# Low halves made by TensorE and ScalarE in PSUM instead of by GpSimd

## The chip, the cores and the metric

One Trainium2 chip, all 8 of its cores. Each core runs the same program on its own 4 of the 32 sequences. The metric is the device time of the slowest core in microseconds. Engines are named as in the profile: PE (TensorE), ACT (ScalarE), DVE (VectorE), POOL (GpSimd), SP (SyncE, which here only issues DMAs).

## What is computed

For each of 32 sequences: a layer norm of the tokens `x`, an alignment of the context to them by dynamic time warping, an add, a second layer norm and a mixture of 8 routed experts and 1 shared one. Cut to what matters:

```python
def _pairwise_euclidean(a, b): ...            # sqrt(max(aa + bb - 2ab, 0))
def _dtw_cost(D): ...                         # R[i,j] = D[i,j] + min(R[i-1,j], R[i,j-1], R[i-1,j-1])
def _backtrack(R, T1, T2): ...                # argmin step from the end to (0, 0)
expanded = zeros.at[j_idx].add(small[i_idx] * valid)     # rows of ctx summed along the path
...
x = x + tanh(g_xattn[0]) * xattn(ctx_1024, layernorm(x))
n = layernorm(x)
shared = silu(n @ sW1 + sb1) @ sW2 + sb2
activation = sqrt(softplus(n @ routing_W.T + expert_bias))       # top 2 of 8
hdn = silu(n @ rW1[e] + rb1[e]);  y = hdn @ rW2[e] + rb2[e]
x = x + tanh(g_ffn[0]) * (shared + sum_e combine[e] * y[e])
```

Shapes: x and ctx (32, 128, 256), rW1 (8, 256, 128), rW2 (8, 128, 256), all float32.

## The kernel before

A core's time has four parts, in this order.

**Start.** Loads, statistics, transposes, squared distances by PE, roots by ACT (L507) into `Dst`, and DMAs that skew `Dst` into `Dall`. DVE begins the forward pass when these DMAs have landed.

**Forward pass.** DVE runs 70 diagonal steps (L1186, L1192, L1195), and for each pair of steps one comparison each for `run_min` (L1149) and `LF` (L1154), and from step 6 on one scan `RL` (L1163, function `runs`). ACT turns each `LF` into `run_add` (L559, `run_steps(m)`, m from 0 to 34). `runs(m)` waits for `run_steps(m)`: DVE runs behind its own comparison by some two pairs, which is all that ACT may be late. In the same loop over m ACT has a list of pieces `prep`, one set behind each `run_steps`, and from m = 8 on a table evacuation every second m (L568, `tables(g)`). PE makes table g from RL by 8 matmuls (L850, L851). Behind the last scans DVE finds the best crossing and waits for the first half of table 15.

**Walk.** 63 dependent DVE steps of the same kind (L1248, one input in PSUM, `far_iota`, one in SBUF, `table`), with three small operations between them (L1238, L1242, L1243 `colpos`). It leaves the path in `VH`.

**Tail.** PE transposes the result (L929), DVE and ACT make masks, PE multiplies the masks with context rows and with the products made in advance, then routing, hidden layers and the second products.

In the shade of the forward pass and the walk stands work that needs no path. To keep float32 accuracy in float16 matmuls, each operand is split in a high half (a cast to float16) and a rest (value minus high half, cast to float16), and a product is three matmuls: high·high, high·rest, rest·high (`products`, L869 to L871). The operands so split are the tokens `xTs`, the turned and centred context `cTs`, `w1`, `w2`, the routing weights, context rows `cts`, the bias rows, and `made`: the first products of tokens and of context with w1, in 24 chunks of 128x384 (4 batches x 3 trios of experts, for both). ACT makes high halves, POOL makes every rest by `low` (L393: a subtraction of two SBUF operands). For a chunk: PE makes it in one of 4 PSUM banks (`first_products`), ACT copies it to `chunk_f` (`evacuate_chunk`, L655 or L657), ACT casts that (`chunk_high`, L661), POOL subtracts. Chunks 0 to 5 fall in the forward pass (`FIRST` = 7 to `FINAL` = 12 of the tables), 6 to 23 in the walk. Each engine runs its program in the order written, so a wait in it holds everything behind it. Before each of tables 13 to 15 PE has 3 idle-work matmuls (`raise_clock(3)`, L769), and near the walk's end 9 more. PE reaches L929 only after the last chunk, 48 small routing products (8 columns wide, `ro_ps`), 4 float32 matmuls of the tokens (L919) and those 9.

Of the kernel before, what the change touches and what calls it, by code (L numbers as in the profile page):

```python
# [5 lines left out]
ALU = mybir.AluOpType  # L6
# [7 lines left out]
P = 128  # L14
# [11 lines left out]
FIRST = 7  # L26
FINAL = 12
# [3 lines left out]
def build_kernel(nc, x, ctx_in, g_xattn, g_ffn, routing_W, expert_bias, sW1, sb1, sW2, sb2,  # L31
# [23 lines left out]
    with ctx:  # L55
# [3 lines left out]
        def sem(name):  # L59
# [7 lines left out]
        cen = sb("cen", [P, KT, P])  # L67
        cTs = sb("cTs", [P, 2, KT, B, P], F16)
# [8 lines left out]
        chunk_f = sb("chunk_f", [P, 3, TRIO * H])  # L77
# [167 lines left out]
        WHOLE = KT * NE * H  # L245
        w1flat = w1f[:, :, :, :].rearrange("p k e h -> p (k e h)")
# [5 lines left out]
        HALVES = [slice(0, WHOLE // 2), slice(WHOLE // 2, WHOLE)]  # L252
# [10 lines left out]
        pCen = [bank[i][:, :].rearrange("p (k n) -> p k n", k=B) for i in range(KT)]  # L263
        pChunk = [bank[k][:, 0:TRIO * H] for k in range(RING)]
# [13 lines left out]

        CHUNKS = B * (NE // TRIO)
        BIAS_AT = (2 * CHUNKS - 10, 2 * CHUNKS - 4)  # L280

        def chunk(n, part):

            kind, k, trio = n // CHUNKS, n % CHUNKS // (NE // TRIO), n % (NE // TRIO)
            return made[:, kind, part, k, TRIO * trio:TRIO * trio + TRIO, :].rearrange("p e h -> p (e h)")
# [48 lines left out]
        def _(pool):  # L334
# [82 lines left out]
            for i in range(KT):  # L417
                pool.wait_ge(turnh_r, i + 1)
                low(cTs[:, 1, i, :, :], turned[:, i, :, :], cTs[:, 0, i, :, :]).then_inc(turnl_r, 1)

# [13 lines left out]

            for k, part in enumerate(HALVES):
                pool.wait_ge(w1h_r, k + 1)
                low(w1lo[:, part], w1flat[:, part], w1hi[:, part]).then_inc(w1l_r, 1)
            pool.wait_ge(rwF_r, 4)
            low(rwT[:, 1, :, :], rwF[:, :, :], rwT[:, 0, :, :]).then_inc(rwl_r, 1)
            pool.wait_ge(w2h_r, 4)  # L440
            low(w2lo, w2flat, w2hi).then_inc(w2l_r, 1)
            for n in range(2 * CHUNKS):
                pool.wait_ge(ch_hi, n + 1)
                low(chunk(n, 1), chunk_f[:, n % 3, :], chunk(n, 0)).then_inc(ch_lo, 1)
                if n == CHUNKS + 2:
                    pool.wait_ge(cth_r, 2)
                    low(cts[:, 1, :, :].rearrange("p b d -> p (b d)"), ctmp,
                        cts[:, 0, :, :].rearrange("p b d -> p (b d)")).then_inc(ctl_r, 1)
# [967 lines left out]
```

## Time and profile before

| | us |
|---|---|
| runs (3), slowest core | 150.71, 151.60, 151.91; median 151.6 |
| profiled execution, its own time | 150.23 |
| its slowest core (core 2), span of the trace | 148.4 |
| the other cores' spans | 145.7 to 148.3 |
| busy PE / DVE / ACT / POOL | 95.8 / 115.7 / 93.1 / 74.3 |
| chain by engine | DVE 63%, PE 14%, DMA 8% |

The span runs from the core's first instruction to its last; the execution's own time adds 1.8 us around it. Busy times overlap, so they say which engine is full on the average, not what ends the run. The chain is the sequence of instructions and waits that ended last. The granted clock is the share of full speed that TensorE was given: 1.00 is 2.4 GHz, 0.50 is 1.2 GHz.

### The profile page before, as it was taken

How to read it: one execution, taken by the hardware profiler on the slowest of the kernel's cores; microseconds unless marked ns; L12 is line 12 of the kernel's file. 1: busy time of each engine (PE TensorE's matmuls, PEld its weight loads, DVE VectorE, ACT ScalarE, POOL GpSimd, SP SyncE). 2: the span in 40 equal slices, each digit the busy share in tenths (PEclk: the TensorE clock that was granted, in tenths of full speed). 3: DMA queues.
4: the chain of work that ended last, by engine and by line, in shares of the span. 5: the costliest groups of instructions: out<-in, count | busy, mean ns of one | idle time of the engine just before them, and what ended most of it. 6: DMA issues, size and time to landing. Idle time of an engine off the chain costs nothing.

```text
span 148.4 us, 2826 instructions; the slowest of 8 cores (145.7 to 148.4 us)
## 1 busy us (share of the span) xinstructions
PE 95.8 (65%) x768; PEld 70.7 (48%) x768; DVE 115.7 (78%) x719; ACT 93.1 (63%) x225; POOL 74.3 (50%) x111
## 2 busy tenths in 40 slices
PE   4889900005250246709864899996958999899970
PEld 4679300004140144406443856553737898576760
DVE  5685400899999999999999679999997869887230
ACT  3467994296499099226645498994882667695500
POOL 6560598325589500942243009779992335375620
PEclk9999975555555555675899599989999999999997
DMA  4699131000000000000000000000000000000005
GB/s 126 194 271 294 42 55 29 0 0 4 2 0 0 0 2 0 0 0 0 7 0 0 0 2 0 7 0 0 0 9 0 4 0 4 0 0 4 0 0 141
DMA packets 6843, 4.45 MB, mean 30 GB/s; under 512 B 1738, under 2 KB 6812, under 8 KB 6828
## 3 DMA queue, kind: packets, MB, share of 16 engines
q1 hardware_dynamic: 6556, 4.07, 10.3%
q10 hardware_dynamic: 144, 0.13, 0.4%
q0 software_dynamic: 128, 0.07, 0.3%
q8 instruction: 6, 0.10, 0.3%
q14 instruction: 9, 0.07, 0.2%
HBM read 3.44 MB, written 0.52 MB: 27 GB/s over the span
## 4 chain that ended last, share of the span: by engine, by line
DVE 63%; PE 14%; DMA 8%; issue 4%; ACT 4%; SPq 2%; POOL 2%; DVEq 0%; ACTq 0%
DVE junk L1248 15%; DVE arena L1186 12%; PE bank L990 8%; DVE RL L1163 6%; DVE arena L1195 5%; DMA Dall<-Dst 5%; DVE arena L1192 4%; DVE run_min L1149 3%; ACT Dst L507 3%; DVE run_min L1171 3%; DVE LF L1154 3%; DMA xt<-x 3%; SPq L290 1%; DVE colpos L1243 1%; PE bank L1003 1%
## 5 line engine op out<-in xcount | busy, mean ns | idle before, releaser
L393 POOL TENSOR_TENSOR made<-chunk_f,made 128x384 f16<-128x384 f32 x24 | 21.6, 914 | 22.7 <-ACT made L661 22.7
L1186 DVE TENSOR_TENSOR arena<-arena 128x32 f32<-128x32 f32 x70 | 22.7, 325 | 9.6 <-DMA Dall<-Dst 9.6
L850 PE MATMUL bank<-RL,spreadM 128*128 128x128 f16 x64 | 13.8, 289 | 24.2 <-DVE RL L1163 24.0
L1248 DVE SCALAR_TENSOR_TENSOR junk<-bank,VH,table 128x128 f32<-128x128 f32 x63 | 22.1, 351 | 3.5 <-ACT table L568 1.3
L559 ACT ACTIVATE run_add<-LF 128x64 f16<-128x64 f16 x35 | 8.8, 253 | 22.6 <-DVE LF L1154 22.5
L850 PEld LDWEIGHTS bank<-RL,spreadM 128*128 128x128 f16 x64 | 8.1, 130 | 28.5 <-DVE RL L1163 28.3
L1192 DVE TENSOR_TENSOR_SCAN arena<-arena,Dall 128x33 f32<-128x33 f32 x70 | 15.0, 215 | 0.0
L393 POOL TENSOR_TENSOR Dall<-xnT,Dall 128x512 f16<-128x512 f32 x9 | 10.4, 1159 | 8.1 <-ACT Dall L746 6.7
L851 PE MATMUL bank<-RL,spreadM 128*128 128x128 f16 x64 | 14.0, 293 | 0.0
L769 PE MATMUL bank<-ident,ones 128*128 128x128 f32 x62 | 10.7, 325 | 4.0 <-POOL ones L344 2.2
L990 PE MATMUL bank<-w,Dall 128*128 128x256 f16 x108 | 13.0, 273 | 0.2 <-POOL Dall L393 0.2
L661 ACT CAST made<-chunk_f 128x384 f16<-128x384 f32 x24 | 12.1, 508 | 0.0
L1163 DVE TENSOR_TENSOR_SCAN RL<-run_add,run_min 128x66 f16<-128x66 f16 x35 | 11.9, 340 | 0.1
L769 PEld LDWEIGHTS bank<-ident,ones 128*128 128x128 f32 x62 | 9.5, 232 | 4.5 <-ACT lgs L704 2.2
L990 PEld LDWEIGHTS bank<-w,Dall 128*128 128x128 f16 x108 | 10.0, 98 | 2.7 <-issue 1.3
L568 ACT ACTIVATE table<-bank 128x512 f16<-128x512 f32 (+1 forms) x17 | 9.4, 558 | 2.0 <-PE bank L851 2.0
L1195 DVE STREAM_SHUFFLE arena<-arena 128x1 f32<-128x1 f32 x68 | 9.9, 146 | 0.0
L869 PE MATMUL bank<-w,xTs 128*128 128x384 f16 x24 | 9.3, 388 | 0.0
L869 PE MATMUL bank<-w,cTs 128*128 128x384 f16 x24 | 8.1, 336 | 1.9 <-ACT chunk_f L657 1.9
L861 PE MATMUL bank<-wpart,ones 128*128 128x4 f32 x2 | 0.6, 366 | 13.5 <-ACT made L615 13.5
L870 PE MATMUL bank<-w,xTs 128*128 128x384 f16 x24 | 9.1, 378 | 0.0
L393 POOL TENSOR_TENSOR w<-w2f,w 128x2304 f16<-128x2304 f32 x1 | 4.5, 4548 | 8.9 <-ACT w L631 8.9
(279 smaller groups left out, 313.8 us busy)
## 6 DMA issues: line engine op xcount, KB each, us to landing
w1f<-L_ffn_rW SPq DMA_DIRECT2D x2, 512.0 KB, 7.3
w2f<-L_ffn_rW SPq DMA_DIRECT2D x1, 1024.0 KB
xt<-x SPq DMA_DIRECT2D x4, 128.0 KB, 3.5
out<-sq SPq DMA_DIRECT2D x2, 256.0 KB, 3.2
ct<-ctx SPq DMA_DIRECT2D x3, 128.0 KB, 4.1
Dall<-Dst SPq DMA_DIRECT2D x6, 35.0 KB
ct<-ctx ACTq DMA_DIRECT2D x1, 128.0 KB, 2.8
w1f<-L_ffn_sW SPq DMA_DIRECT2D x1, 128.0 KB, 4.9
```

The lines of the kernel that those rows point to most:

```text
L393: return nc.gpsimd.tensor_tensor(o, whole, high, ALU.subtract)
L661: nc.scalar.copy(chunk(n, 0), chunk_f[:, n % 3, :]).then_inc(ch_hi, 1)
L769: nc.tensor.matmul(o, ones[:, :], ident[:, :], start=True, stop=True)
L850: nc.tensor.matmul(pTab[g % 3][:, q, :], spreadM[:, 0, q, :], RL[:, rows, 0:W], start=True, stop=False)
L851: mm = nc.tensor.matmul(pTab[g % 3][:, q, :], spreadM[:, 1, q, :], RL[:, rows, 1:W + 1], start=False, stop=True)
L869: nc.tensor.matmul(o, lhsT(0, i), rhs(0, i), start=(i == 0), stop=False)
L990: mm = nc.tensor.matmul(pY[k], halves[:, s % 3, a, S * k:S * k + S], w2[:, b, (s - 1) % NE, :], start=(s == 0 and k % 2 == 0 and (a, b) == ...
L1163: nc.vector.tensor_tensor_scan(RL[:, rows, :].rearrange("p t w -> p (t w)"), run_add[:, rows, :].rearrange("p t w -> p (t w)"), run_min[:, ...
L1186: nc.vector.tensor_tensor(M[:, t, 1:W + 1], R[:, t, 1:W + 1], R[:, t, 0:W], ALU.min).then_inc(mrow, 1)
L1192: nc.vector.tensor_tensor_scan(R[:, t + 1, :], M[:, t, :], Dall[:, :, t], BIG, ALU.min, ALU.add).then_inc(costs, 1)
L1195: nc.vector.stream_shuffle(M[:, t + 1, 0:1], R[:, t, W:W + 1], shift[1]).then_inc(mrow, 1)
L1248: nc.vector.scalar_tensor_tensor(out=junk[:, :], in0=far_iota, scalar=VH[:, i + 1:i + 2], in1=table[:, i, :], op0=ALU.is_le, op1=ALU.mult, ...
```

## The change

- **Rests in PSUM.** A new list `ITEMS` of 33: 2 of tokens (128x512), 2 of context, 5 blocks of w1 (four of 512 columns, one of 256), 24 chunks. Each has one of 4 PSUM banks in turn. PE (or, for w1, ACT) fills the bank; ACT casts it to the high half; PE adds minus the high half to the same bank by one float16 matmul with `less_identh` (`take_high`); ACT casts the bank again to the rest (`leave_rest`). POOL has no part in it. `chunk_f` is gone.
- **Tokens** are no longer copied from `xnT`: ACT scales `xn` by `xs` (`centred`, 4 x 128x256, waiting for `vs_r` from POOL), PE turns them by float32 matmuls. So chunks and logits need no scale afterwards, and the copies of the routing sums are 2 instead of 5.
- **Context**: PE multiplies with `cen_scaled`, which ACT makes at m = 4; the float32 matmuls move from the start into the forward pass.
- **w1**: scaled twice by ACT, once into PSUM (`fill`), once into the high half (`w1_high`).
- **Order on ACT**: two token items are made between the roots and `run_steps(0)`. From m = 6 on, one entry of `pieces` behind each `run_steps`; tables from m = 9. After table 15: biases, context rows, w2 (scaled and cast, both halves), and then the 38 entries that are left, from (`leave_rest`, chunk item 13).
- **Order on PE**: context items between `pSum` and `tables(0)`; `take_high` of w1 blocks 4 to 8 right behind tables 0, 1, 3, 4, 6; two chunks behind table 7; then one `take_high` and one `fill` behind tables 8 to 12. No `raise_clock` before the last tables.
- **POOL** subtracts only routing weights, bias rows, context rows (`cts`) and w2, the last two in the walk.

```diff
@@ POOL
-            pool.wait_ge(xh_r, 1)
-            low(xTs[:, 1, :, :], xnT[:, 0, :, :], xTs[:, 0, :, :]).then_inc(xl_r, 1)
...
-            for k, part in enumerate(HALVES):
-                pool.wait_ge(w1h_r, k + 1)
-                low(w1lo[:, part], w1flat[:, part], w1hi[:, part]).then_inc(w1l_r, 1)
             pool.wait_ge(rwF_r, 4)
             low(rwT[:, 1, :, :], rwF[:, :, :], rwT[:, 0, :, :]).then_inc(rwl_r, 1)
-            pool.wait_ge(w2h_r, 4)
+            pool.wait_ge(b_part, 1)
+            low(b2rest[:, :], b2[:, :], b2part[:, 0, :]).then_inc(b_part, 1)
+            pool.wait_ge(cth_r, 1)
+            low(cts[:, 1, :, :], ct[:, :, :], cts[:, 0, :, :]).then_inc(ctl_r, 1)
+            pool.wait_ge(w2h_r, 2)
             low(w2lo, w2flat, w2hi).then_inc(w2l_r, 1)
-            for n in range(2 * CHUNKS):
-                pool.wait_ge(ch_hi, n + 1)
-                low(chunk(n, 1), chunk_f[:, n % 3, :], chunk(n, 0)).then_inc(ch_lo, 1)
...
@@ ACT
+            def centred(b):
+                if b == 0:
+                    act.wait_ge(vs_r, 1)
+                    act.wait_ge(sq_r, B)
+                nc.scalar.mul(xc[:, b, :], xn[:, b, :], xs[:, b:b + 1]).then_inc(xc_r, 1)
+            def fill(n):
+                act.wait_ge(rest_r, n - RING + 1)
+                act.wait_ge(wscale_r, 3)
+                nc.scalar.mul(item_bank(n), w1flat[:, BLOCKS[ITEMS[n][1]]], wscale[:, 0:1]).then_inc(fill_r, 1)
+            def w1_high(n):
+                nc.scalar.mul(item_half(n, 0), w1flat[:, BLOCKS[ITEMS[n][1]]], wscale[:, 0:1]).then_inc(high_r, 1)
+            def leave_high(n):
+                act.wait_ge(fill_ps, n + 1 - (len(BLOCKS) if n >= FIRST_CHUNK else 0))
+                nc.scalar.copy(item_half(n, 0), item_bank(n)).then_inc(high_r, 1)
+            def leave_rest(n):
+                act.wait_ge(rest_ps, n + 1)
+                nc.scalar.copy(item_half(n, 1), item_bank(n)).then_inc(rest_r, 1)
...
-            first_prep()
+            squares_total()
+            weight_squares(0, w1flat[:, HALVES[0]], 0, 0)()
+            weight_squares(1, w1flat[:, HALVES[1]], 1, 0)()
+            for b in range(B):
+                centred(b)
             nc.scalar.preload_act_table_set("silu_and_others")
+            leave_high(0)
+            leave_high(1)
+            leave_rest(0)
+            leave_rest(1)
...
+            LEAVE = 6
+            pieces = [(leave_high, 2), (leave_high, 3), (leave_rest, 2), (fill, 4), (w1_high, 4), (leave_rest, 3)]
+            for n in range(5, FIRST_CHUNK):
+                pieces += [(fill, n), (w1_high, n), (leave_rest, n - 1)]
+            pieces += [(leave_rest, FIRST_CHUNK - 1), (leave_high, FIRST_CHUNK)]
+            for n in range(FIRST_CHUNK + 1, NITEMS):
+                pieces += [(leave_high, n), (leave_rest, n - 1)]
+            pieces += [(leave_rest, NITEMS - 1)]
...
             for m in range(NPAIR):
                 run_steps(m)
...
+                if m >= LEAVE:
+                    leave(m - LEAVE)
                 if m >= FIRST_TABLE and (m - FIRST_TABLE) % 2 == 0:
+                    tables((m - FIRST_TABLE) // 2)
...
+            biases()
             bias_part(0)()
+            context_rows()
+            second_weights()
+            bias_part(1)()
+            for at in range(NPAIR - LEAVE, len(pieces)):
+                leave(at)
+                if at == NPAIR - LEAVE + 16:
+                    bias_part(2)()
             nc.scalar.preload_act_table_set("natural_log_exp_and_others")
@@ PE
+            def take_high(n):
+                pe.wait_ge(high_r, n + 1)
+                if ITEMS[n][0] == "w1":
+                    pe.wait_ge(fill_r, ITEMS[n][1] + 1)
+                nc.tensor.matmul(item_bank(n), less_identh[:, :], item_half(n, 0), start=False, stop=True,
+                                 skip_group_check=True).then_inc(rest_ps, 1)
+            fill(0)
+            fill(1)
+            take_high(0)
+            take_high(1)
...
+            fill(2)
+            fill(3)
+            take_high(2)
+            take_high(3)
+            W1_AFTER = {0: 4, 1: 5, 3: 6, 4: 7, 6: 8}
+            IN_LOOP = 12
+            for g in range(NTAB):
                 tables(g)
+                if g in W1_AFTER:
+                    take_high(W1_AFTER[g])
+                if g == 7:
+                    fill(FIRST_CHUNK)
+                    fill(FIRST_CHUNK + 1)
+                if 8 <= g <= IN_LOOP:
+                    take_high(g + 1)
+                    fill(g + 3)
+            for n in range(IN_LOOP + 4, NITEMS):
+                take_high(n - 2)
+                fill(n)
+            take_high(NITEMS - 2)
+            take_high(NITEMS - 1)
```

PE's `fill(n)` waits for `rest_r` of item n - 4 (the bank is free), for tokens for `xc_r`, for context for `cens_r` and at the first for `wsum_r` 8 (`all_squares`, m = 5, since that sum lies in the same bank); chunk 0 waits until all nine items ahead of it are at rest.

## Rows read from the trace of the kernel before

**Rows 1.** The page, chain that ended last, shares of the span by line

```profile
DVE junk L1248 15%; DVE arena L1186 12%; PE bank L990 8%; DVE RL L1163 6%; DVE arena L1195 5%; DMA Dall<-Dst 5%; DVE arena L1192 4%; DVE run_min L1149 3%; ACT Dst L507 3%; DVE run_min L1171 3%; DVE LF L1154 3%; DMA xt<-x 3%; SPq L290 1%; DVE colpos L1243 1%; PE bank L1003 1%
```

**Rows 2.** Timeline of DVE in the forward pass: start us, us, engine, line

```profile
29.81 0.29 DVE L1163 TENSOR_TENSOR_SCAN RL<-run_add,run_min 128x66 f16<-128x66 f16 x1
...
34.44 0.28 DVE L1163 TENSOR_TENSOR_SCAN RL<-run_add,run_min 128x66 f16<-128x66 f16 x1
...
45.60 2.39 DVE L1163 TENSOR_TENSOR_SCAN RL<-run_add,run_min 128x66 f16<-128x66 f16 x1
...
59.34 4.51 DVE L1186 TENSOR_TENSOR arena<-arena 128x32 f32<-128x32 f32 x1
...
65.35 0.89 DVE L1186 TENSOR_TENSOR arena<-arena 128x32 f32<-128x32 f32 x1
```

**Rows 3.** Timeline of POOL: start us, us, engine, line

```profile
28.23 0.23 POOL L400 TENSOR_SCALAR ctot<-ctot 128x1 f32<-128x1 f32 x1 [2.68 <-ACT wjunk L574]
...
30.00 0.25 POOL L405 TENSOR_TENSOR xs<-xs,vs 128x4 f32<-128x4 f32 x1
...
45.48 4.69 POOL L393 TENSOR_TENSOR w<-w1f,w 128x1152 f16<-128x1152 f32 x2
```

**Rows 4.** Timeline of DVE, end of the forward pass and the walk

```profile
79.93 0.29 DVE L1163 TENSOR_TENSOR_SCAN RL<-run_add,run_min 128x66 f16<-128x66 f16 x1
...
83.04 0.30 DVE L1163 TENSOR_TENSOR_SCAN RL<-run_add,run_min 128x66 f16<-128x66 f16 x1
...
85.83 0.35 DVE L1248 SCALAR_TENSOR_TENSOR junk<-bank,VH,table 128x128 f32<-128x128 f32 x1 [1.33 <-ACT table L568]
...
100.07 2.23 DVE L1243 TENSOR_SCALAR colpos<-iotaS,lower 128x128 f32<-128x128 f32 x1
```

**Rows 5.** Timeline of ACT: start us, us, engine, line

```profile
22.00 1.70 ACT L549 ACTIVATE spreadM<-ident 128x128 f16<-128x128 f32 x8
...
29.72 0.26 ACT L559 ACTIVATE run_add<-LF 128x64 f16<-128x64 f16 x1 [0.64 <-DVE LF L1154]
...
34.80 0.16 ACT L620 COPY wsum<-bank 128x4 f32<-128x4 f32 x1 [0.96 <-PE bank L862]
...
85.34 0.66 ACT L568 ACTIVATE table<-bank 128x256 f16<-128x256 f32 x2 [1.26 <-PE bank L851]
...
93.86 1.15 ACT L596 ACTIVATE sq<-ct,gated_scale 128x1024 f32<-128x1024 f32 x1
...
96.29 0.46 ACT L657 COPY chunk_f<-bank 128x384 f32<-128x384 f32 x1
...
97.06 0.48 ACT L657 COPY chunk_f<-bank 128x384 f32<-128x384 f32 x1
```

**Rows 6.** Timeline of PE: start us, us, engine, line

```profile
14.62 3.68 PE L840 MATMUL bank<-cT,cen 128*128 128x512 f32 x8
...
86.11 0.33 PE L871 MATMUL bank<-w,xTs 128*128 128x384 f16 x1
...
87.09 0.33 PE L871 MATMUL bank<-w,xTs 128*128 128x384 f16 x1
...
105.67 0.17 PE L869 MATMUL bank<-rwT,xTs 128*128 128x8 f16 x1
...
106.88 1.97 PE L919 MATMUL bank<-xt,ct 128*128 128x256 f32 x8
...
110.70 2.27 PE L769 MATMUL bank<-ident,ones 128*128 128x128 f32 x18 [1.84 <-ACT lgs L704]
113.70 0.41 PE L929 MATMUL bank<-ident,VD 128*128 128x128 f32 x2 [0.73 <-DVE VD L1253]
```

**Rows 7.** Stretches: busy us (x) of PE, PEld, DVE, ACT, POOL, granted clock, DMA

```profile
20.60:61.60 41.00, 12.66 (x85) 9.38 (x86) 35.15 (x294) 27.14 (x73) 21.70 (x34) 0.50 0.03 5
...
82.10:85.50 3.40, 3.40 (x24) 3.17 (x25) 2.15 (x10) 1.38 (x4) 0.00 (x0) 0.50 0.00 0
...
95.70:99.80 4.10, 3.55 (x19) 1.78 (x18) 3.78 (x24) 4.10 (x11) 2.38 (x3) 0.81 0.01 2
```

More of the change, by code:

```diff
@@ L279, in build_kernel, with item_bank, item_half @@
         CHUNKS = B * (NE // TRIO)
[L280 to L285, printed above, removed]
+        BLOCKS = [slice(n, min(n + 512, WHOLE)) for n in range(0, WHOLE, 512)]
+        ITEMS = ([("token", h) for h in range(2)] + [("context", i) for i in range(KT)]
+                 + [("w1", n) for n in range(len(BLOCKS))] + [("chunk", n) for n in range(2 * CHUNKS)])
+        FIRST_CHUNK = ITEMS.index(("chunk", 0))
+        NITEMS = len(ITEMS)
+        def item_bank(n):
+            kind, at = ITEMS[n]
+            width = {"chunk": TRIO * H}.get(kind, 512)
+            if kind == "w1":
+                width = BLOCKS[at].stop - BLOCKS[at].start
+            return bank[n % RING][:, 0:width]
+        def item_half(n, part):
+            kind, at = ITEMS[n]
+            if kind == "token":
+                return xTs[:, part, 2 * at:2 * at + 2, :].rearrange("p b d -> p (b d)")
+            if kind == "context":
+                return cTs[:, part, at, :, :].rearrange("p b n -> p (b n)")
+            if kind == "w1":
+                return (w1lo if part else w1hi)[:, BLOCKS[at]]
+            made_of, k, trio = at // CHUNKS, at % CHUNKS // (NE // TRIO), at % (NE // TRIO)
+            return made[:, made_of, part, k, TRIO * trio:TRIO * trio + TRIO, :].rearrange("p e h -> p (e h)")
         def send(eng, b, side, done):
@@ new lines, in operand, with fill @@
+            def operand(kind, k):
+                if kind:
+                    return lambda part, i: cTs[:, part, i, k, :]
+                return lambda part, i: xTs[:, part, k, P * i:P * i + P]
+            def fill(n):
+                kind, at = ITEMS[n]
+                o = item_bank(n)
+                if n >= RING:
+                    pe.wait_ge(rest_r, n - RING + 1)
+                if kind == "token":
+                    pe.wait_ge(xc_r, 2 * at + 2)
+                    if at == 0:
+                        pe.wait_ge(xnT_r, 2)
+                        pe.wait_ge(xnT2_r, 2)
+                    for b in (2 * at, 2 * at + 1):
+                        for i in range(KT):
+                            mm = nc.tensor.matmul(o[:, DM * (b % 2) + P * i:DM * (b % 2) + P * i + P],
+                                                  xc[:, b, P * i:P * i + P], ident[:, :],
+                                                  start=(b % 2 == 0 and i == 0), stop=False, skip_group_check=True)
+                elif kind == "context":
+                    pe.wait_ge(cens_r, 1)
+                    if at == 0:
+                        pe.wait_ge(wsum_r, 8)
+                    for j in range(KT):
+                        mm = nc.tensor.matmul(o, cen_scaled[:, (at + j) % 2, :], cT[:, :, P * j:P * j + P],
+                                              start=(j == 0), stop=(j == KT - 1))
+                elif kind == "chunk":
+                    if at == 0:
+                        pe.wait_ge(rest_r, FIRST_CHUNK)
+                    made_of, k, trio = at // CHUNKS, at % CHUNKS // (NE // TRIO), at % (NE // TRIO)
+                    mm = products(o, operand(made_of, k), lambda part, i: w1[:, part, i, TRIO * trio:TRIO * trio + TRIO, :])
+                mm.then_inc(fill_ps, 1)
@@ L924, in _ @@
                 raise_clock(3, bank[4][:, 0:P])
[L926 removed]
+            pe.wait_ge(rest_r, NITEMS)
+            pe.wait_ge(ctl_r, 1)
             pe.wait_ge(vd_r, 1)
```

235 lines of the change are left out of this document (78 added, 157 removed).

## The prediction

> **What bounds the kernel now.** The page's chain comes first [rows 1]: the walk (L1248) has 15% of the span, and the rest of it is mostly DVE's forward pass. So DVE sets the time up to the end of the walk, and every microsecond of ACT, PE and POOL there is free until DVE or the transposes behind the walk (L929) wait for it. The timeline of DVE then shows what the forward pass loses [rows 2]. From 29.81 to 34.44 four pairs of steps pass undisturbed, 1.158 us a pair. Thirty-one pairs from 29.81 would end at 65.7; scan 31 starts at 79.93 [rows 4]. So 14.2 us are lost, and they lie where POOL subtracts: one scan takes 2.39 us just behind the start of POOL's 4.69 us on w1 [rows 2, 3], a 32-column minimum takes 4.51 us, and others of that kind 0.89. The walk, with one input in PSUM, shows no such stretch; only `colpos` does, with 2.23 us [rows 4]. The timelines of ACT and PE [rows 5, 6] and the granted clock [rows 7] give the prices below.
>
> **What goes.** No long subtraction is left in the forward pass: up to 14.2 us. Where `colpos` meets no subtraction, 2 us more of the walk go. The GPSIMD Engine Reference of the Trainium skill (Specifications) says that POOL's SBUF interfaces are shared with VectorE and collide with its two-input and two-port instructions; by that alone, the change would gain these 16 us whole. What follows is what ACT and PE give back, in times of the trace of before.
>
> **Start of the forward pass.** `centred` waits for `vs_r`. POOL's work for it takes 2.0 us (28.23 to 30.25) [rows 3] and can start when POOL has made its constants, at about 23.5: 25.5. Four 256-column multiplications at about 0.35 (the 1024-column one is 1.15 [rows 5]): the first two are there at 26.25, all at 26.9. PE turns an item by four float32 matmuls. Nine of these took 2.27 us at full clock [rows 6], 0.25 each, so 0.5 at the 0.50 that is granted here [rows 7], less the overlap: 1.85 an item. Items 0 and 1 stand at 28.2 and 30.0. Two casts, two `take_high`, two casts of about 0.5 each, in turn between ACT and PE: 31.7. `spreadM` takes 1.6, `far_iota` 0.15 [rows 5]: `run_steps(0)` at 33.5, and scan 0 at 33.8 in place of 29.81. **Lost: 3.9 us.** This wait is new; before, ACT sat idle here.
>
> **Context items.** From `run_steps(1)`, ACT's pieces up to the sum of squares took 34.80 - 29.72 = 5.1 us almost back to back [rows 5], so `all_squares` is at 38.9. Only then may PE fill item 2: two float32 matmuls of 512 columns. Four took 3.68 us at full clock [rows 6], so an item costs 1.8, or 3.5 at half. I take half at first: 42.1 and 44.0. ACT sits in `leave_high(2)` and `leave_high(3)` with `run_steps(7)` and `(8)` behind them; DVE wanted these at 41.9 and a pair later. **Lost: 1.85 us.**
>
> **Tables with `take_high` ahead of them.** ACT's `w1_high` at m = 10, 13, 19 releases a `take_high` (0.43 us at half clock: 512 columns, against (87.09 - 86.11)/6 = 0.163 for 384 at full [rows 6]), and the table stands behind it: 1024 columns, 0.87 at half, 0.2 until ACT sees it, 0.5 to evacuate. The next `run_steps` comes 2 us late against a slack of some two pairs, of which pieces and evacuations take most. Going through m by m, DVE loses about 0.65, 1.15 and 1.2 us: **3.0 us**.
>
> **The first two chunks.** Table 8 waits on PE behind two chunks, which can't start before w1 is at rest (m = 24): 12 x 0.163 = 2.0 us at full clock, 3.9 at half, and the table. **Lost: 0.6 to 2.9 us, taken 2.6**, since PE is little busy before and was granted 0.50 under such a load [rows 7]. Later chunks fit in two pairs (2.3 us).
>
> Sum: 65.7 + 3.9 + 1.85 + 3.0 + 2.6 = 77.0 for scan 31. From there to the walk took 5.9 us [rows 4]; 0.6 was a subtraction and 1.0 the three extra matmuls ahead of table 15, so 4.25. **The walk starts at 81.3 instead of 85.83: 4.6 us gained.**
>
> **The queue beside the walk.** Let W be the walk's start. Before, L929 started at 113.70 = W + 27.9, right behind the walk [rows 6]. Now 16 fills (items 17 to 32) are left behind the wait for `leave_high(15)`, and ahead of that ACT has the end of table 15 and the biases (0.95), context rows (1.15 and about 1.0 for 1024 columns [rows 5]: 2.1) and w2 (twice 1152 columns, scaled and cast, 2.35 each half: 4.7), one bias (0.3), `leave_rest(13)` and `leave_high(15)`: **W + 8.75**. PE has filled its four banks by W + 1 and is idle until then. Then 16 fills and as many `take_high`, seven matmuls each: 7 x 0.163 = 1.14 us a chunk at full clock, 2.28 at half. ACT needs only 97.06 - 96.29 = 0.77 for a pair of its pieces [rows 5], so **PE is the bound**. At 82.1 to 85.5 PE was busy throughout at a granted 0.50, and had full clock only after [rows 7]; I take 4.5 us at half (2 chunks) and 14 at full, 16.0: W + 29.3. The last item goes through ACT once more: W + 30.1. Then, in PE's order, the 48 small products 1.2 (105.67 to 106.88), the tokens 1.95, the nine extra matmuls 2.2 [rows 6]: **L929 at W + 35.4**, while the walk is over at W + 25.4 (`colpos` no longer waits) and DVE waits ten microseconds. That is 7.5 later than before, counted from W. POOL's w2 rest (4.6 us) is done by W + 12.5, beside the walk.
>
> **Tail.** Two copies for five and no wait for the last subtraction: nothing, they stand ahead of L929.
>
> **Total.** -4.6 + 7.5 = **+2.9 us** on the profiled execution: span 148.4 to 151.3, its own time 150.2 to 153.1. That execution lies 1.4 us under the median of its runs, so I put the same difference on the median: 151.6 + 2.9 = **154.5 us**.
>
> **Rivals.**
> - **A, the gain wins.** The waits at m = 12 to 20 are absorbed and the clock is full when the first chunks come: scan 31 at about 72, W = 76.2, 9.6 gained; the queue then costs 5.1 to 7.5. Result 147 to 149.5. For it: the slack of two pairs, and 2.3 to 4 us of my losses rest on the half clock. Against: 0.50 was granted from 20.6 to 61.6 with 12.66 us of PE work in 41 [rows 7]. Chance 0.22.
> - **B, the gains and the queue cancel**, each a little to one side: 150 to 153. Chance 0.20.
> - **C, the queue isn't the bound:** L929 follows the walk at W + 25.4: -4.6 - 2.5 = 144.5. It would need PE to be done with chunks by W + 19, which 18.2 us of matmuls at full clock from W + 8.75 exclude, unless ACT comes much earlier. Chance 0.03.
> - **D, a lower clock in the queue.** A core had 0.81 from 95.7 to 99.8 after 10 us of dense chunks [rows 7]. If the 16 chunks meet that for their second half, 8 x 1.14 x 0.23 = 2.1 us more, for the whole 3.7: 156.5 to 158.5. Chance 0.15. TensorE: Matmul & The Clock Gate (The HAM clock gate, the warning on the peak-current limiter) in the Trainium skill says that a die whose cores run dense matmuls together is held at such a reduced rate while the load lasts; by it, D would be the rule, and the row shows it for 4 us only.
>
> My own case has 0.40. Faster by over 1% (about what a measurement of this kernel can tell from none): A and C, 0.25. Slower by over 1%: mine and D with part of B, 0.58. Range: from 148 (most of A) to 159 (D, with PE's start at half clock a little longer).
>
> **What would show it.** Right: no DVE instruction of the forward pass over 1 us that is busy, but idle gaps ahead of L1163 released by ACT `run_add`, the first of some 4 us; w2's subtraction beside L1248 without a longer step; and DVE idle some 10 us between `VD` and `hiC`, released by PE, with L929 behind L919 and L769. Wrong: if L929 starts within 2 us of the walk's end, the queue was mis-sized; if the walk starts before 78, the forward losses were; if chunks beside the walk come 0.8 us apart, ACT was the bound.

## The result, and the profile after

The changed kernel takes 157.34 us (median of 5 runs, 155.80 to 158.15), the kernel before, run beside it, 151.47 us (150.71 to 151.91). The ratio is 1.037, with a 95% interval from 1.032 to 1.042: **slower**, by 5.9 us (the ratio is of the executions in which neither die ran slower than the other). Forecast were 154.5 us, with 148 to 159 as range, and slower as the likeliest sign. The profiled execution of after took 155.8 us, against 150.2 before: 5.6 us more, where the sum said 2.9.

The page of after, for its slowest core (core 5): the rows of busy time, the granted clock in 40 slices, the chain that ended last by engine and the start of it by line.

```profile
span 154.0 us, 2860 instructions; the slowest of 8 cores (150.4 to 154.0 us)
...
PE 105.3 (68%) x799; PEld 78.1 (51%) x799; DVE 100.1 (65%) x720; ACT 97.6 (63%) x241; POOL 44.1 (29%) x82
...
PEclk9965555555559955555999975899999999999999
...
PE 47%; ACT 19%; DVE 16%; POOL 6%; issue 5%; DMA 3%; SPq 1%; DVEq 0%; POOLq 0%
```

The kernel before ended on a chain led by DVE's walk and scans [rows 1]; now PE has 47% of it and DVE 16%. DVE's idle time shows where it waits for others. From section 5 of the same page (busy us, mean ns of one, then idle us ahead of the group and what ended it):

```profile
L1291 DVE SCALAR_TENSOR_TENSOR junk<-bank,VH,table 128x128 f32<-128x128 f32 x63 | 22.1, 351 | 2.7 <-ACT table L592 0.5
L1206 DVE TENSOR_TENSOR_SCAN RL<-run_add,run_min 128x66 f16<-128x66 f16 x35 | 10.0, 287 | 14.8 <-ACT run_add L583 14.6
...
L1229 DVE TENSOR_TENSOR arena<-arena 128x32 f32<-128x32 f32 x70 | 12.8, 183 | 4.9 <-DMA Dall<-Dst 4.9
```

L1206 is the scan that was L1163. None of its 35 is stretched (mean 287 ns), and the 32-column minima have a mean of 183 ns, where single ones had taken 0.89 and 4.51 us [rows 2]. Instead the scans wait 14.6 us for ACT's `run_add`. The change took out what it set out to take out, and got idle time in its place. DVE's timeline of core 5 has these waits in brackets, in order of time:

```profile
37.69 0.30 DVE L1206 TENSOR_TENSOR_SCAN RL<-run_add,run_min 128x66 f16<-128x66 f16 x1 [7.51 <-ACT run_add L583]
...
47.46 0.29 DVE L1206 TENSOR_TENSOR_SCAN RL<-run_add,run_min 128x66 f16<-128x66 f16 x1 [1.61 <-ACT run_add L583]
...
49.18 0.30 DVE L1206 TENSOR_TENSOR_SCAN RL<-run_add,run_min 128x66 f16<-128x66 f16 x1 [0.47 <-ACT run_add L583]
...
54.08 0.30 DVE L1206 TENSOR_TENSOR_SCAN RL<-run_add,run_min 128x66 f16<-128x66 f16 x1 [0.18 <-ACT run_add L583]
...
57.73 0.30 DVE L1206 TENSOR_TENSOR_SCAN RL<-run_add,run_min 128x66 f16<-128x66 f16 x1 [1.25 <-ACT run_add L583]
...
66.16 0.30 DVE L1206 TENSOR_TENSOR_SCAN RL<-run_add,run_min 128x66 f16<-128x66 f16 x1 [1.26 <-ACT run_add L583]
...
75.52 0.29 DVE L1206 TENSOR_TENSOR_SCAN RL<-run_add,run_min 128x66 f16<-128x66 f16 x1 [2.35 <-ACT run_add L583]
...
111.36 0.29 DVE L1296 COPY VD<-VH 128x256 f32<-128x256 f32 x1
120.65 0.35 DVE L1301 COPY hiC<-bank 64x4 f32<-64x4 f32 x2 [9.00 <-PE bank L973]
```

Every wait that the prediction named is there: the start, the two context items (47.46 and 49.18), three tables, the first two chunks (75.52) and the 9 us behind the walk. The walk begins at 86.21, where it began at 85.83 before [rows 4]: the forward pass, freed of POOL, has gained nothing on this core. On six others it begins at 82.6 to 84.3. What stands ahead of the last wait is PE's queue. Three places of PE's timeline on core 5:

```profile
94.67 0.50 PE L900 MATMUL bank<-made,less_identh 128*128 128x384 f16 x1 [8.28 <-ACT made L544]
...
96.88 0.52 PE L900 MATMUL bank<-made,less_identh 128*128 128x384 f16 x1
...
99.51 0.33 PE L900 MATMUL bank<-made,less_identh 128*128 128x384 f16 x1
...
100.65 0.33 PE L900 MATMUL bank<-made,less_identh 128*128 128x384 f16 x1
...
116.42 1.97 PE L962 MATMUL bank<-xt,ident_xt 128*128 128x256 f32 x8
```

PE does nothing for 8.28 us, until ACT comes back from the context rows and w2. Its first chunk then takes 2.21 us (94.67 to 96.88), a later one 1.14 (99.51 to 100.65), and the tokens follow the last at 116.42, 5.1 us behind the end of the walk. The clock in these stretches of core 5 (start:end, length, busy us and instructions of PE, PEld, DVE, ACT, POOL, then the granted clock, the DMA share and GB/s):

```profile
71.00:87.00 16.00, 14.12 (x118) 9.15 (x116) 12.79 (x130) 11.00 (x31) 0.16 (x1) 0.92 0.01 2
87.00:91.00 4.00, 0.00 (x0) 0.00 (x0) 3.59 (x20) 3.94 (x4) 2.53 (x2) 0.97 0.00 0
91.00:98.00 7.00, 3.33 (x12) 1.64 (x13) 6.38 (x35) 5.55 (x11) 4.45 (x2) 0.53 0.00 1
98.00:117.00 19.00, 18.59 (x155) 11.70 (x153) 12.51 (x72) 14.75 (x33) 0.81 (x2) 1.00 0.01 3
```

PE had the full clock from 74 up to the walk, lost it near 90.8, after more than 4 us without a matmul, and was back at the full one (2.4 GHz) by 98. The 19 us of chunks that follow are granted 1.00 throughout.

**The start is not the same on all cores.** The first wait ends at 37.69 on core 5 and at 36.92 on core 7, but between 33.07 and 34.60 on the other six, where 33.8 was forecast. On core 5 the clock fell just as the distances began. Two stretches on core 5:

```profile
4.00:8.00 4.00, 2.62 (x15) 2.01 (x14) 2.75 (x10) 2.25 (x8) 2.12 (x6) 1.00 0.75 210
8.00:14.00 6.00, 5.77 (x30) 5.44 (x29) 3.27 (x15) 2.60 (x10) 2.22 (x6) 0.57 0.91 218
```

and on core 4:

```profile
4.00:8.00 4.00, 3.34 (x16) 2.62 (x15) 2.75 (x11) 1.66 (x6) 2.45 (x6) 1.00 0.86 249
8.00:14.00 6.00, 6.00 (x44) 5.96 (x44) 3.66 (x18) 3.10 (x12) 1.90 (x5) 1.00 0.98 269
```

and on core 1:

```profile
4.00:8.00 4.00, 2.67 (x15) 1.99 (x14) 2.73 (x10) 2.15 (x8) 2.09 (x6) 1.00 0.64 178
8.00:14.00 6.00, 5.75 (x49) 5.04 (x47) 4.38 (x19) 3.74 (x13) 2.25 (x6) 1.00 1.03 289
```

Core 5 gets through 30 matmuls from 8 to 14 us, core 4 through 44 and core 1 through 49. The eight distance matmuls of one batch (L824) on core 5:

```profile
12.62 1.81 PE L824 MATMUL bank<-cT,xnT 128*128 128x64 f32 x8
```

and on core 1:

```profile
11.30 1.00 PE L824 MATMUL bank<-cT,xnT 128*128 128x64 f32 x8
```

There are four such groups, one a batch: 1.81 us each on cores 5 and 7, and 1.00 for at least the last three on the other six. ACT's square roots (L504) end at 20.55 on core 5 and at 17.84 on core 4. POOL sends the result, and then has its own list (the constants `sel`, `iotaS`, `iotaL`, and only then the six small instructions that end in `vs_r`), here on core 5:

```profile
21.55 0.97 POOL L382 MEMSET sel<- 24x1024 bf16 x1
...
23.26 3.54 POOL L394 TENSOR_SCALAR_AFFINE_SELECT sel<-sel 24x1024 bf16<-24x1024 bf16 x3
26.89 0.31 POOL L410 TENSOR_SCALAR ctot<-ctot 128x1 f32<-128x1 f32 x1
...
28.77 0.26 POOL L415 TENSOR_TENSOR xs<-xs,vs 128x4 f32<-128x4 f32 x1
```

`vs_r` comes at 29.0 there instead of 25.5, and everything from `centred` to scan 0 follows it.

### The profile page after: what moved, and what is told of

Its sections match the earlier page's. It is cut to its first block, busy times and chain, and to the rows that moved or that the text cites. A ratio compares the mean times of both kernels' runs of the same rounds, so it can differ in the third digit from the quotient of the medians.

```text
span 154.0 us, 2860 instructions; the slowest of 8 cores (150.4 to 154.0 us)
## 1 busy us (share of the span) xinstructions
PE 105.3 (68%) x799; PEld 78.1 (51%) x799; DVE 100.1 (65%) x720; ACT 97.6 (63%) x241; POOL 44.1 (29%) x82
## 4 chain that ended last, share of the span: by engine, by line
PE 47%; ACT 19%; DVE 16%; POOL 6%; issue 5%; DMA 3%; SPq 1%; DVEq 0%; POOLq 0%
PE bank L1032 7%; PE bank L854 5%; PE bank L856 5%; PE bank L855 5%; PE bank L824 4%; PE bank L900 4%; PE bank L886 3%; DMA xt<-x 3%; PE bank L878 2%; POOL sel L394 2%; ACT run_add L583 2%; DVE RL L1206 2%; ACT table L592 2%; ACT w2f L672 2%; ACT made L517 1%
## 5 line engine op out<-in xcount | busy, mean ns | idle before, releaser
L1206 DVE TENSOR_TENSOR_SCAN RL<-run_add,run_min 128x66 f16<-128x66 f16 x35 | 10.0, 287 | 14.8 <-ACT run_add L583 14.6
L544 ACT CAST made<-bank 128x384 f16<-128x384 f32 x24 | 11.4, 475 | 7.7 <-PE bank L856 7.7
L1229 DVE TENSOR_TENSOR arena<-arena 128x32 f32<-128x32 f32 x70 | 12.8, 183 | 4.9 <-DMA Dall<-Dst 4.9
L900 PE MATMUL bank<-made,less_identh 128*128 128x384 f16 x24 | 8.2, 342 | 8.7 <-ACT made L544 8.7
L909 PE MATMUL bank<-RL,spreadM 128*128 128x128 f16 x64 | 11.2, 255 | 1.3 <-DVE RL L1206 1.3
L549 ACT CAST made<-bank 128x384 f16<-128x384 f32 x24 | 11.5, 480 | 0.0
L910 PE MATMUL bank<-RL,spreadM 128*128 128x128 f16 x64 | 11.2, 254 | 0.0
L878 PE MATMUL bank<-ident,sq 128*128 128x128 f32 x16 | 3.8, 431 | 10.6 <-ACT sq L529 10.6
L407 POOL TENSOR_TENSOR b2rest<-b,b2part 9x256 f32<-9x256 f32 x1 | 0.7, 657 | 34.8 <-ACT b2part L648 34.8
L900 PE MATMUL bank<-w,less_identh 128*128 128x512 f16 (+1 forms) x5 | 2.6, 521 | 11.4 <-ACT w L539 11.4
L854 PE MATMUL bank<-w,xTs 128*128 128x384 f16 x24 | 9.1, 377 | 1.2 <-ACT w L549 1.2
L878 PEld LDWEIGHTS bank<-ident,sq 128*128 128x128 f32 x16 | 3.5, 330 | 10.7 <-ACT sq L529 10.7
L855 PE MATMUL bank<-w,xTs 128*128 128x384 f16 x24 | 8.9, 369 | 0.0
L856 PE MATMUL bank<-w,xTs 128*128 128x384 f16 x24 | 8.8, 367 | 0.0
```

Of the source, the lines that this page charges most:

```text
L549: nc.scalar.copy(item_half(n, 1), item_bank(n)).then_inc(rest_r, 1)
L854: nc.tensor.matmul(o, lhsT(0, i), rhs(0, i), start=(i == 0), stop=False)
L855: nc.tensor.matmul(o, lhsT(0, i), rhs(1, i), start=False, stop=False)
L856: mm = nc.tensor.matmul(o, lhsT(1, i), rhs(0, i), start=False, stop=(i == KT - 1))
L900: nc.tensor.matmul(item_bank(n), less_identh[:, :], item_half(n, 0), start=False, stop=True, skip_group_check=True).then_inc(rest_ps, 1)
L1206: nc.vector.tensor_tensor_scan(RL[:, rows, :].rearrange("p t w -> p (t w)"), run_add[:, rows, :].rearrange("p t w -> p (t w)"), run_min[:, ...
```

## The experiments

Five terms were in dispute: the nine matmuls, what ACT does ahead of the queue, the clock in it, the small waits of the forward pass, and the start. To these comes the price of a POOL subtraction. W is the start of the walk on a core and T that of the transposes behind it (L973); T - W was 34.0 to 34.2 on every core of after. The kernel before took 152.09 us beside the first four experiments and 152.4 beside the other four, each four on a chip of their own, and 151.47 beside after; so an experiment's time is compared with 157.34 only to about 1 us. T - W repeats within 0.3 us over the cores of a kernel in most runs and is the finer measure.

**Without the nine matmuls.**

```diff
-            for i in range(HS - 8, HS - 2, 2):
-                pe.wait_ge(walk, i)
-                raise_clock(3, bank[4][:, 0:P])
```

> The changed kernel without the nine float32 matmuls (L769 before) that PE runs ahead of the transposes behind the walk. Theory Q (PE's in-order queue of chunks, small products, tokens and these nine ends last): the transposes start 2.1 to 2.3 us earlier counted from the walk's start (34.1 before in the changed kernel's trace, then 31.9), DVE's wait for PE behind the walk falls from 9.0 to about 6.8 us, and the time falls by about 2.2 us, to some 155. Rival (something else, ACT's logits copies or POOL, ends last): the time stays at 157.

156.5 us, ratio 1.027 (1.024 to 1.031), where 155 was expected. T - W is 32.2 to 32.4. The wait behind the walk, on core 5:

```profile
121.32 0.35 DVE L1297 COPY hiC<-bank 64x4 f32<-64x4 f32 x2 [7.36 <-PE bank L969]
```

They cost 1.9 us (34.16 to 32.26, mean of the cores), and nothing is lost without them: from the transposes to the end it is 33.8 us as before. The time shows only 0.8 of it; in its profile four of the eight cores have a late scan 0 (37.9 to 38.0), where after has two. They had been put there to fill an idle PE; where PE is the bound, they are work ahead of the work.

**Chunk pieces first, context rows and w2 between them.**

```diff
-            context_rows()
-            second_weights()
-            bias_part(1)()
             for at in range(NPAIR - LEAVE, len(pieces)):
                 leave(at)
-                if at == NPAIR - LEAVE + 16:
-                    bias_part(2)()
+                n = at - NPAIR + LEAVE
+                if n == 5:
+                    context_rows()
+                elif n == 13:
+                    second_weights(0)
+                elif n == 21:
+                    second_weights(1)
...
```

> The changed kernel with ACT's order behind table 15 turned round: the chunk pieces start at once, and context rows and the two halves of w2 stand between them (behind the 6th, 14th and 22nd piece). Same work. Theory Q, with the 7.8 us of rows and w2 ahead of the pieces as the main cost: PE goes on without a pause at the full clock, 16 chunks at 1.14 us with one us lost at each inserted block, so the transposes follow the walk at W + 25.5 instead of W + 34.1, and the time falls by about 8.6 us, to some 149, below the kernel before. Rival R (the queue is too long in itself for the walk, order or not): PE ends near W + 30 and the time falls by 4 us at most.

153.8 us, ratio 1.009 (1.004 to 1.014). T - W is 30.0, not 25.5: about half of the expected gain, and in size what the rival R said. PE's idle times on core 4:

```profile
85.18 0.34 PE L907 MATMUL bank<-made,less_identh 128*128 128x384 f16 x1 [1.17 <-ACT made L544]
...
89.95 0.34 PE L907 MATMUL bank<-made,less_identh 128*128 128x384 f16 x1 [1.18 <-ACT made L544]
...
96.06 0.34 PE L907 MATMUL bank<-made,less_identh 128*128 128x384 f16 x1 [1.39 <-ACT made L544]
...
102.18 0.34 PE L907 MATMUL bank<-made,less_identh 128*128 128x384 f16 x1 [1.39 <-ACT made L544]
```

The wait of 8.28 us is gone. The first of these four is the start of the queue; the other three stand behind the context rows and the two halves of w2: each block of 2.1 to 2.4 us on ACT lets PE run dry for 1.2 to 1.4. R's reason, a queue too long in whatever order, doesn't hold: in the last experiment below the same chunks end 4.2 us sooner, 1.9 of them by the nine matmuls.

**Keeping the clock.** 32 float32 matmuls into a bank that nobody reads, where PE waits beside the walk.

```diff
             for n in range(IN_LOOP + 4, NITEMS):
+                if n == IN_LOOP + 4:
+                    pe.wait_ge(tab_r, NTAB + 1)
+                    raise_clock(32, bank[4][:, 0:P])
```

> The changed kernel with 32 float32 matmuls of 128 columns into a free bank while PE waits for the first chunk piece beside the walk, so that its clock stays up. Theory: the granted clock is 1.00 when the chunks begin; the first two chunks take 1.14 us instead of 2.2, and the transposes start 2 to 2.5 us earlier counted from W: about 155. Rival (the half clock costs nothing since ACT is the bound there): no change, 157.

156.55 us, ratio 1.028 (1.023 to 1.032). On core 4 the granted clock is 1.00 in 88:95 and 95:116, and T - W is 32.6 on all cores: 1.5 us for the clock of the first chunks. The time shows only part of it (157.34 to 156.55, not run side by side), since four of its eight cores have a late scan 0 (37.7 to 38.4), where after has two.

**The `take_high` of w1 behind the other tables.**

```diff
-            W1_AFTER = {0: 4, 1: 5, 3: 6, 4: 7, 6: 8}
+            W1_AFTER = {1: 4, 2: 5, 4: 6, 5: 7, 7: 8}
```

> The changed kernel with the rests of w1's blocks taken behind the table that ACT evacuates next, not ahead of it (after tables 1, 2, 4, 5, 7 in place of 0, 1, 3, 4, 6). Theory F (DVE's waits of 1.25 and 1.26 us at run_add 14 and 20, and 0.18 at 12, come from the matmul and its wait ahead of the table): these go, scan 31 comes 2.5 us earlier counted from scan 0, the walk starts as much earlier, and the time falls to about 155. Rival (ACT's load, not PE's order, makes it late): the gaps stay, 157.

154.41 us, ratio 1.014 (1.009 to 1.019). DVE's waits on core 5, all of them behind the first:

```profile
44.17 0.29 DVE L1206 TENSOR_TENSOR_SCAN RL<-run_add,run_min 128x66 f16<-128x66 f16 x1 [1.74 <-ACT run_add L583]
...
46.32 0.29 DVE L1206 TENSOR_TENSOR_SCAN RL<-run_add,run_min 128x66 f16<-128x66 f16 x1 [0.91 <-ACT run_add L583]
...
68.70 0.29 DVE L1206 TENSOR_TENSOR_SCAN RL<-run_add,run_min 128x66 f16<-128x66 f16 x1 [1.53 <-ACT run_add L583]
```

The three waits of 0.18, 1.25 and 1.26 are gone, as theory F had it, and the one at the chunks is 0.8 to 1.2 shorter. The walk starts at 78.7 to 79.4 on the four cores with scan 0 at about 34, some 4 us sooner than on those of after. Yet only 2.9 us arrive in the time (157.34 to 154.41, not run side by side). T - W has grown to 34.3 to 34.9, and three late cores (scan 0 at 37.7 to 39.0) end last.

**POOL's `vs_r` ahead of its constants.** The six small instructions that give `vs_r` stand ahead of `sel`, `iotaS` and `iotaL` instead of behind them.

```diff
+            pool.wait_ge(csum_r, 1)
+            own(nc.gpsimd.tensor_scalar(ctot[:, :], ctot[:, :], 1e-20, None, ALU.max))
...
+            nc.gpsimd.tensor_tensor(xs[:, :], xs[:, :], vs[:, 0:1].to_broadcast([P, B]), ALU.mult).then_inc(vs_r, 1)
```

> The changed kernel with POOL's work for vs_r (its sum and powers, 2.0 us) moved ahead of its constants for the gate rows (sel3, three selects of 1.2 us), so that it starts when ACT's sum of squares is there. Theory S: the tokens' scale is there 5 us earlier; on a core whose roots end at 17.2 scan 0 comes at about 30 instead of 34 (DVE's own start, set by the DMAs, is the bound again), and on the cores whose clock was at half in the first microseconds, whose roots end at 20.5, at 31.5 to 33 instead of 38. These cores are the slowest, so the time falls by 4 to 5.5 us, to some 152. Rival (the late cores are late by their DMAs, as they would be in the kernel before): scan 0 moves on the normal cores alone, and the time falls by 1 us or less.

152.97 us, ratio 1.005 (1.001 to 1.009): the largest gain of a single edit, 4.4 us. POOL on core 5, whose roots end as late as 20.70:

```profile
21.78 0.23 POOL L390 TENSOR_SCALAR ctot<-ctot 128x1 f32<-128x1 f32 x1
...
23.53 0.20 POOL L395 TENSOR_TENSOR xs<-xs,vs 128x4 f32<-128x4 f32 x1
```

and DVE's first scan on the same core:

```profile
32.40 0.30 DVE L1207 TENSOR_TENSOR_SCAN RL<-run_add,run_min 128x66 f16<-128x66 f16 x1 [0.59 <-ACT run_add L584]
```

Its five late cores reach scan 0 at 32.1 to 32.7, and its three early ones at 30.5 to 30.9. So the start term is made of POOL's constants, 5.3 us of them: without them in front, an early core has scan 0 within 1 us of where the kernel before had it (30.0), and a late core is 1.7 us behind an early one, with them 3.6 (below). T - W stays at 34.1 to 34.3.

**One chunk ahead of table 8 instead of two.**

```diff
                 if g == 7:
                     fill(FIRST_CHUNK)
-                    fill(FIRST_CHUNK + 1)
                 if 8 <= g <= IN_LOOP:
+                    fill(g + 2)
                     take_high(g + 1)
-                    fill(g + 3)
+            fill(IN_LOOP + 3)
```

> The changed kernel with one chunk instead of two ahead of table 8 on PE, the second behind it. Theory (DVE's wait of 2.35 us at run_add 26 is table 8 standing behind two chunks): table 8 is there 1 to 1.9 us earlier, the gap ahead of scan 26 falls to 0.5 to 1.3 us, the second chunk's cast then waits but with slack, and the time falls by about 1 us. Rival (the half clock at that point alone is the cause): the gap stays over 2 us.

157.77 us, ratio 1.038 (1.033 to 1.042): no gain, where 1 us was expected. The wait itself does as expected, on core 3:

```profile
72.13 0.30 DVE L1206 TENSOR_TENSOR_SCAN RL<-run_add,run_min 128x66 f16<-128x66 f16 x1 [1.22 <-ACT run_add L583]
...
73.66 0.30 DVE L1206 TENSOR_TENSOR_SCAN RL<-run_add,run_min 128x66 f16<-128x66 f16 x1 [0.28 <-ACT run_add L583]
```

2.74 us there in after, 1.50 here. But T - W is 34.7 to 34.9 instead of 34.2: the chunk that was put off is done in the queue, at the bound, and gives 0.7 of the 1.2 back. The 0.5 us that is left is less than the time can show.

**The kernel before, with w1's subtraction done twice.**

```diff
-                low(w1lo[:, part], w1flat[:, part], w1hi[:, part]).then_inc(w1l_r, 1)
+                for again in range(2):
+                    own(low(w1lo[:, part], w1flat[:, part], w1hi[:, part]))
+                nc.gpsimd.memset(back[:, 0:1], 0.0).then_inc(w1l_r, 1)
```

> The kernel before, with POOL's subtraction for w1 (two halves, 4.7 us together) done twice, same result. Theory (a subtraction of two SBUF operands on POOL holds DVE for all its length in the forward pass): four DVE waits of about 2.3 us instead of two, scan 31 comes 4.7 us later, and the time rises by 4.7 us, to some 156.5. Rival (DVE was held by something else that happened at the same time, such as ACT's reads): a rise under 1 us.

155.51 us, ratio 1.017 (1.010 to 1.024). From scan 0 to scan 31 it takes 54.3 us on each of the 8 cores, 50.1 before: 4.2 us for subtractions whose result is the same. (4.7 were expected; of each held instruction its own 0.2 to 0.3 us isn't lost.) The time rose by 3.1 us, with an interval of 1.5 to 3.7; why it shows less than the path was not resolved. POOL on core 3:

```profile
48.73 4.82 POOL L393 TENSOR_TENSOR w<-w1f,w 128x1152 f16<-128x1152 f32 x2
...
53.67 4.80 POOL L393 TENSOR_TENSOR w<-w1f,w 128x1152 f16<-128x1152 f32 x2
```

and DVE beside it, the same core:

```profile
48.85 2.39 DVE L1165 TENSOR_TENSOR_SCAN RL<-run_add,run_min 128x66 f16<-128x66 f16 x1
51.25 2.38 DVE L1151 TENSOR_TENSOR run_min<-arena 128x64 f16<-128x64 f32 x1
...
53.84 2.23 DVE L1188 TENSOR_TENSOR arena<-arena 128x32 f32<-128x32 f32 x1
...
56.13 2.42 DVE L1194 TENSOR_TENSOR_SCAN arena<-arena,Dall 128x33 f32<-128x33 f32 x1
```

Four subtractions, four DVE instructions of 0.2 to 0.3 us, each of which now ends with its subtraction. While POOL subtracts, DVE gets one such instruction done per subtraction.

**All of it together.** `W1_AFTER` and POOL's order as above, no nine matmuls, and the queue in smaller steps: chunk pieces first, and the context rows in 2 parts and w2 in 4, one part of about 0.6 us behind every second chunk piece.

```diff
+            for h in range(2):
+                extra += [(row_scaled, h), (row_high, h)]
+            for q in range(4):
+                extra += [(second_scaled, q), (second_high, q)]
             for at in range(NPAIR - LEAVE, len(pieces)):
                 leave(at)
+                n = at - NPAIR + LEAVE
...
+                elif n >= 5 and n % 2 == 1 and (n - 5) // 2 < len(extra):
+                    piece, which = extra[(n - 5) // 2]
+                    piece(which)
```

> The changed kernel with four repairs at once: POOL's scale chain first; w1's rests behind the tables; beside the walk, the chunk pieces at once and context rows and w2 in small pieces (512 and 576 columns) between them, one behind every second; no nine matmuls ahead of the transposes. If the terms add: on a normal core scan 0 at 30, scan 31 at 70.5, walk at 75 (84.2 in the changed kernel), transposes 25.5 us behind its start instead of 34.1, so 100 to 102 instead of 118.4: 15 to 17 us less in all, 139 to 142, which is below the kernel before (152) by 6 to 8%. Rival (the gains of the forward pass are lost again, since the same PE work must fit in less time): no more than 8 us under the changed kernel, 149.

**140.1 us** (median of 4 runs, 139.83 to 140.54), where 139 to 142 was expected, beside 152.4 for the kernel before: 8% faster than it, and faster than after by 17 us. Its page:

```profile
span 138.7 us, 2830 instructions; the slowest of 8 cores (132.9 to 138.7 us)
...
PE 107.0 (77%) x781; PEld 76.0 (55%) x781; DVE 100.3 (72%) x720; ACT 96.7 (70%) x247; POOL 43.8 (32%) x82
```

and DVE at the end of the walk, on its slowest core (core 7):

```profile
105.40 0.35 DVE L1322 COPY hiC<-bank 64x4 f32<-64x4 f32 x2 [0.75 <-PE bank L994]
```

DVE waits 0.75 us behind the walk instead of 9.0 (0.59 in the kernel before). PE waits for ACT only twice in the queue, 1.17 us at its start and 0.41 at its end; between them the chunks are 1.14 us apart at first and 1.28 to 1.43 where a part stands between the pieces. Against core 5 of after, scan 0 comes 4.2 us sooner (33.45), the scans 0 to 31 take 2.8 less (41.3) and T - W 8.3 less (25.76). Together that is the 15.3 us between the two spans. Small steps and the missing nine matmuls were not run apart in this order; by the first experiment the nine are 1.9 of it.

## Why the prediction was right, and by how much it was off

**What went.** Right. Of the 14.2 us of stretched instructions in the forward pass none is left, and `colpos` no longer waits. The doubled subtraction shows the cause by itself, so it is shown and not only argued. By the sharing alone the change would have gained 16 us, and what it lost stands elsewhere. The GPSIMD Engine Reference of the Trainium skill (Specifications) has the SBUF interfaces shared between the two engines, and the trace agrees.

**The ledger of the miss.** The sign, and the place of every wait, were forecast; the size was not: 2.9 us slower was forecast, 5.9 were measured. Both sums are made for the profiled execution and its slowest core. They differ by 2.6 us (span 154.0 for 151.4; the prediction's text rounds it to 151.3):

| step | forecast | measured, core 5 | difference |
|---|---|---|---|
| scan 0 | 33.8 | 37.69 | +3.9 |
| scans 0 to 31 | 43.2 | 44.04 | +0.8 |
| scan 31 to walk | 4.25 | 4.48 | +0.2 |
| walk to L973 (T - W) | 35.4 | 34.02 | -1.4 |
| L973 to the end | 34.7 | 33.8 | -0.9 |

The largest term is off by 3.9 us, and the total by only 2.6 because the last two are off the other way. That is luck, not accuracy.

**The start of the forward pass is the step that was mis-sized**: 3.9 us forecast, 7.9 measured (29.81 to 37.69). Its mechanism holds; on an early core the working is right to a tenth at both ends (core 6: `vs_r` at 25.46, scan 0 at 33.90) and to 0.4 us between them. What failed is the sentence that POOL has its constants at about 23.5: on core 5 it had them at 26.89. The 23.5 was read from one execution in which the roots ended between 16.6 and 17.7 on all eight cores. That is not the rule. In the six profiles of kernels with this start (after and the five variants that leave the start alone) 17 of 48 core starts are late: the roots end at 20.5 to 21.8 and scan 0 stands at 36.9 to 39.0 (median 37.9). The 31 early ones have it at 33.1 to 36.0 (median 34.3). All 17 late cores took 1.81 us for each of the four groups of L824, and all 31 early ones 1.00 for the last three. On 10 of the 17 the granted clock fell to 0.54 to 0.68 from 8 to 14 us; on the other 7 the record shows 1.00 all the while, though the matmuls came at the same slow pace. In the two profiles with the start of before, the 12 early ones have scan 0 at 29.2 to 31.0 (median 30.0), and the 4 late ones at 31.7 to 33.1 (median 32.1). A late core costs 2.1 us there and 3.6 here.

The reason is in the order of work. Before, DVE's first step waits for the transfer of the distances (26.38 on core 2, released by `Dall<-Dst`), and ACT and POOL have time to spare. Now a chain of PE, ACT, POOL's constants, ACT and PE again leads to scan 0, and a late root goes through it whole. With `vs_r` first on POOL, a late core costs 1.7 us and the kernel wins 4.4. The metric is the slowest core, so one late core of eight is enough. Of the 2.6 us missed, 1.8 are this: the slowest early core of after has a span of 152.2, the slowest of all 154.0.

**Context items, tables, first chunks.** Forecast 1.85, 3.0 and 2.6; the waits on core 5 are 2.1 (1.61 + 0.47), 2.7 (0.18 + 1.25 + 1.26) and 2.35. On early cores the context waits are longer (1.73 + 1.12 on core 3) and the one at the chunks is 2.74. Placed and sized about right, but for the first table, with 0.18 instead of 0.65. The other 1.0 us between scans 0 and 31 is in no wait of the prediction: 0.6 are three pairs that take 1.30, 1.36 and 1.37 us instead of the 1.158 taken for all (one pair of before has 1.36 there too), and some 0.1 goes at each pair with a wait.

**The queue beside the walk.** Right in kind: PE is the bound, chunks come 1.14 us apart, and DVE waits 9.0 to 9.2 us on all cores, for 10 forecast. PE came back at W + 8.5, as worked out, and was at half clock for 3 us instead of 4.5. With that, the tokens start at W + 30.2 instead of 31.3, and the two steps behind them take 3.8 instead of 4.1: the 1.4 us too much. Two edits give the price of its parts: 1.9 us for the nine matmuls (taken as 2.2) and 1.5 for the clock (taken as 2.3, two chunks at 1.14). The 8.3 us of PE's first wait are worth 4.1 when its cause is spread in blocks of over 2 us, and with the parts of 0.6 us and no nine matmuls the transposes follow the walk within 0.7 us.

**The tail** was taken as unchanged and is 0.9 us shorter. From L973 to the last two products of DVE (L1386 before, L1429 now) it is 29.66 us before and 29.63 now, so the difference lies in the write of the output behind them, which the change doesn't touch (from issue to landing 3.2 us before and 2.3 now).

**The rivals.** A fell: none of the waits was absorbed except part of one, and the walk starts at 82.6 to 86.2, not at 76.2. B fell with it. C fell: L973 comes 9 us behind the walk. D fell by the row of 98:117 above, with 1.00 (and by the chunks, 1.14 us apart); no core of after was held at 0.81 in its chunks, where the kernel before had it for 4 us [rows 7], on cores 0 to 3 alike (0.81 from 96 to 99, all of one die) and on none of 4 to 7. The Trainium skill's TensorE: Matmul & The Clock Gate (The HAM clock gate, the warning on the peak-current limiter) would have the clock of a die reduced while its cores run dense matmuls together. The kernel before agrees with it for those 4 us; sixteen chunks on eight cores at once didn't meet it in after, and the measurement decides. The time of D, 156.5 to 158.5, is the one measured, but by another cause.

**What stays open.** Why the clock falls near 8 us on some cores and not on others. On core 5 PE had been busy for 2.62 us of the four before and on core 4 for 3.34, with 210 and 249 GB/s of inputs coming in. A slower arrival of the inputs doesn't explain it: core 1 had 2.67 us and 178 GB/s, kept 1.00 and was early.

## What to carry to other kernels

Work that is moved off a contended engine lands in two queues, and there it counts by its place: look for what stands ahead of the new dependency on each engine (here 5.3 us of constants on POOL, and 7 us of ACT's work on operands that PE didn't need yet), since putting it behind instead turned a loss of 5.9 us into a gain of 12. Where the metric is the slowest core, read the start on all cores and in more than one execution before a step there is priced. And a bound engine keeps busy only if its feeder is never away for longer than the buffers last. With four banks and 1.14 us a chunk, blocks of over 2 us on ACT left PE dry for 1.2 to 1.4 us each; parts of 0.6 us only stretched the chunks to 1.3 to 1.4 us.

## What the runs showed of the hardware

- **A VectorE instruction beside a GpSimd subtraction** is not slowed by a factor but held until the subtraction ends: 0.2 to 0.3 us became 2.23 to 2.42, whether scan, minimum or addition, each time beside a subtraction of half of 4.8 us. The walk's instructions, with one input in PSUM, kept their 0.35 us beside the 4.55 us on w2 (the row of POOL below, core 5 of after). The Trainium skill's SBUF — State Buffer (SBUF: two separate sides) calls the shared ports an exclusive lock that is held for the whole instruction, and the trace agrees.

```profile
93.64 4.55 POOL L407 TENSOR_TENSOR w<-w2f,w 128x2304 f16<-128x2304 f32 x1 [2.55 <-ACT w L674]
```

- **TensorE's granted clock differs from core to core in one execution of one program**: 0.57 on core 5 and 1.00 on core 4 in the same 6 us, with 30 and 44 matmuls done in them. The roots, which wait for these, end 2.7 us apart. The recorded clock alone doesn't tell it all: on 7 of 17 late cores it shows 1.00 while the same matmuls take 1.81 us instead of 1.00, as on the cores with a recorded 0.5. Whether the record misses the half clock there is not shown, so the durations have to be read with it.
- **Dense chunks beside each other on all eight cores ran at full clock** for 19 us, with 1.00 granted and the chunks 1.14 us apart, where before the four cores of one die had 0.81 for some 4 us after 10 us of them, and the four of the other didn't. What makes the difference was not tried.
